# A vision tower with routed experts: two copies moved behind the last scatter, and one copy split over two engines

## What was changed

GpSimd's two scatters of the last tile now come ahead of the two small copies that keep the second-last tile's logits and top two values. For position 0, VectorE copies only the first half of the transposed rows (features 0 to 95, PSUM bank 0), and ScalarE copies the second half (bank 7) after its own wait for the transposes. TensorE waits for ScalarE's half ahead of the first matmul that reads it (m = 0, q = 1). The other positions are copied as before.

```diff
@@ gpsimd
             scatter_rows(LAST - 2)
             scatter_rows(LAST - 1)
+            scatter_rows(LAST)
             keep(LAST - 1)
-            scatter_rows(LAST)
             keep(LAST)
@@ scalar
             overflow(act, spare_tile)
+
+            act.wait_ge(sem("xe_t"), 1)
+            act.activation(xeT[:, 1, 0:WIDTHS[0]], PS[0:HALF, 7, 0:WIDTHS[0]], ACT.Copy).then_inc(sem("xeT_half"), 1)
 
             for k in range(EXPERTS):
@@ tensor, layer1
                     for q in range(2):
+                        if k == 0 and m == 0 and q == 1:
+                            pe.wait_ge(sem("xeT_half"), 1)
                         ins = pe.matmul(PS[:, L1_BANKS[m], 0:W], W1[slot][:, q, m * P:(m + 1) * P], xeT[:, q, 0:W], start=(q == 0), stop=(q == 1))
@@ vector, turned
                 if W <= 2 * P:
                     dve.tensor_copy(xeT[:, :, 0:W], PS[0:HALF, 0, :].rearrange("p (c t) -> p c t", c=2)[:, :, 0:W]).then_inc(sem("xeT"), 1)
+                elif k == 0:
+                    dve.tensor_copy(xeT[:, 0, 0:W], PS[0:HALF, 0, 0:W]).then_inc(sem("xeT"), 1)
                 else:
                     dve.tensor_copy(xeT[:, 0, 0:W], PS[0:HALF, 0, 0:W])
                     dve.tensor_copy(xeT[:, 1, 0:W], PS[0:HALF, 7, 0:W]).then_inc(sem("xeT"), 1)
```

## What the kernel has to compute

```python
def reference(x, cls_tok, tok_w, tok_b, ...):
    h = patchify(x) @ tok_w.T + tok_b                 # 32 images, 64 patches of 32x32, D = 192
    h = concat([cls_tok, h], axis=1)                  # 65 tokens an image
    h = h + attention(layernorm(h)) * rezero          # 12 heads, rotary, sinks, causal
    xt = layernorm(h).reshape(-1, 192)
    scores = softmax(xt @ gate_w.T)                   # 32 experts
    topk_w, topk_idx = top_k(scores, 2)
    topk_w = topk_w / (topk_w.sum(-1) + 1e-20)
    # each token goes through its two experts:
    a = gelu(xt @ W1[e] + b1[e])                      # 192 -> 512
    b = gelu(a @ W2[e] + b2[e])                       # 512 -> 512
    z = b @ W3[e] + b3[e]                             # 512 -> 64
    y = sum over the two of topk_w * (z @ Wl[e] + bl[e])   # 64 -> 192
    return h + y
```

## Baseline

| | before |
|---|---|
| median of 3 runs | 533.56 us (532.93 to 537.29) |
| the profiled execution's own time | 533.0 us |
| its span | 531.2 us |
| TensorE busy | 481.9 us, 91% of the span |
| VectorE, ScalarE, GpSimd busy | 218.2, 231.2, 140.2 us |
| TensorE matmuls of layers 1 and 2 | 77.4 and 163.6 us |
| share of TensorE in the chain that ended last | 70% |

### One profiled run, no edit

One profiled execution on the slowest core, in us unless ns is written; L12 is line 12 of the kernel. 1 busy time (PEld: TensorE's weight loads), 2 busy tenths in 40 slices (PEclk: granted clock), 3 DMA queues, 4 the chain that ended last, 5 costly groups with the idle time before them and its releaser, 6 DMA issues.

```text
span 531.2 us, 11376 instructions
## 1 busy us (share of the span) xinstructions
PE 481.9 (91%) x3913; PEld 417.3 (79%) x3914; DVE 218.2 (41%) x727; ACT 231.2 (44%) x555; POOL 140.2 (26%) x260
## 2 busy tenths in 40 slices
PE   2998987999999998789999999999999999999930
PEld 2987985778787776676677999888899999999920
DVE  5433634787887888720211212112122222222217
ACT  3743624666666654122222333333444444444414
POOL 0000101366676676800201311222221111111110
PEclk9999998999999999879999999999999999999975
DMA  7832793000000000179434666567878999899238
GB/s 246 294 120 85 270 382 120 2 12 22 32 32 22 22 31 26 60 210 280 151 109 150 186 204 201 172 224 207 265 219 251 285 289 272 259 257 309 94 102 275
DMA packets 66474, 89.64 MB, mean 169 GB/s; under 512 B 21750, under 2 KB 35936, under 8 KB 66422
## 3 DMA queue, kind: packets, MB, share of 16 engines
q1 hardware_dynamic: 62278, 80.68, 50.7%
q0 software_dynamic: 3792, 7.42, 4.1%
q10 hardware_dynamic: 352, 0.88, 0.6%
HBM read 70.41 MB, written 18.55 MB: 167 GB/s over the span
## 4 chain that ended last, share of the span: by engine, by line
PE 70%; DVE 4%; DMA 3%; issue 3%; POOL 2%; ACT 0%; POOLq 0%; DVEq 0%; SPq 0%; ACTq 0%
PE PS L1173 28%; PE PS L1163 14%; PE PS L1182 4%; PE PS L789 4%; PE PS L1192 3%; PE PS L964 3%; PE PS L1152 2%; PE PS L980 2%; PE PS L792 2%; PE PS L919 2%; PE PS L933 2%; PE PS L900 2%; DMA results<-arena 1%; DMA W<-results 1%; DMA slots<-row,slu 1%
## 5 line engine op out<-in xcount | busy, mean ns | idle before, releaser
L1173 PE MATMUL PS<-arena,W 128*128 128x128 f32 (+12 forms) x1024 | 163.6, 308 | 0.0
L1173 PEld LDWEIGHTS PS<-arena,W 128*128 128x128 f32 x1024 | 140.1, 191 | 17.3 <-issue 9.6
L772 ACT ACTIVATE arena<-PS,b12s 128x128 f32<-128x128 f32 (+12 forms) x128 | 50.9, 398 | 149.2 <-PE PS L1173 149.2
L589 POOL DMA_INDIRECT results<-arena x48 | 45.8, 954 | 239.5 <-DVE arena L1654 135.8
L1163 PE MATMUL PS<-arena,W 96*128 96x128 f32 (+12 forms) x512 | 77.4, 304 | 0.5 <-DVE arena L1639 0.5
L1163 PEld LDWEIGHTS PS<-arena,W 96*128 96x128 f32 x512 | 69.6, 191 | 5.1 <-issue 0.7
L767 ACT ACTIVATE arena<-PS,b12s 128x128 f32<-128x128 f32 (+12 forms) x128 | 50.9, 398 | 26.5 <-PE PS L1163 19.1
L1645 DVE COPY arena<-PS 64x128 f32<-64x128 f32 (+12 forms) x32 | 10.6, 330 | 112.6 <-PE PS L1182 112.6
L835 PE MATMUL PS<-tokwT,arena 128*128 128x192 f32 x256 | 44.3, 327 | 0.9 <-issue 0.5
L835 PEld LDWEIGHTS PS<-tokwT,arena 128*128 128x128 f32 x256 | 41.2, 190 | 1.4 <-issue 0.8
L1654 DVE COPY arena<-PS 128x192 f32<-128x192 f32 (+1 forms) x32 | 14.1, 439 | 67.1 <-PE PS L1192 67.1
(11 more groups left out here) (259 smaller groups left out, 690.5 us busy)
## 6 DMA issues: line engine op xcount, KB each, us to landing
W<-in_L_ffn_W_dram SPq DMA_DIRECT2D x32, 1024.0 KB, 7.8
W<-in_L_ffn_W_dram SPq DMA_DIRECT2D x32, 384.0 KB, 4.1
slots<-pad SPq DMA_DIRECT2D x1, 9312.0 KB, 29.7
arena<-in_x_dram SPq DMA_DIRECT2D x16, 512.0 KB, 4.3
W<-in_L_ffn_W_dram SPq DMA_DIRECT2D x32, 128.0 KB
W<-results SPq DMA_DIRECT2D x3, 768.0 KB, 6.1
arena<-slots SPq DMA_DIRECT2D x10, 194.0 KB, 2.5
arena<-slots SPq DMA_DIRECT2D x19, 97.0 KB, 4.7
```

What stands on the lines that cost most here:

```text
L589: pool.indirect_dma_start(out=results, out_offset=bass.IndirectOffsetOnAxis(ap=xs[k % 4][0:rows, c, D:D + 1].bitcast(u32), axis=0), in_=yb ...
L772: act.activation(h2b[:, m, 0:W], PS[:, L2_BANKS[m], 0:W], ACT.Gelu, bias=b12s[:, 4 + m, k:k + 1]).then_inc(sem("g2"), 1)
L1173: ins = pe.matmul(PS[:, L2_BANKS[m], 0:W], W2[slot][:, q, m * P:(m + 1) * P], h1b[:, q, 0:W], start=(q == 0), stop=(q == 3))
```

## Expected

The prediction took one chain between routing and experts as the bound: last scatters, landing, rows' load, transposes, copy, layer 1. Earlier scatters (0.2 us) plus the split copy (0.4) took 0.6 us off 533.56, giving 533.0 us, range 532.1 to 534.0.

## Timing with the edit

About level: a run takes 0.44% less time than it did.

The kernel after took 532.33 us (median of 22 runs, 530.24 to 538.48), the kernel before, run beside it, 534.29 us (median of 22). The ratio is 0.9956, with a 95% interval of 0.9938 to 0.9975; of 534.29 us that is 2.4 us less, with 1.3 to 3.3 us as its bounds. One of the 22 runs of the kernel after (538.48 us) was in the slower state and is left out of the ratio, which comes from the comparison of the runs and not from the two medians, whose own difference is 2.0 us. The forecast was 0.6 us less, and its range allowed for 1.5 us less at most. The direction was right, the size was not: the gain is four times the forecast, by the interval two to five and a half times.

A forecast was written before the change was run, and what follows sets the result against it.

The forecast's parts named there:

- Both last scatters, and their landing, come 0.2 us earlier: Between routing and experts: without the copies between them, GpSimd's last two scatters start and land 0.2 us earlier.
- TensorE's warming matmuls end 1.0 us before the rows arrive, so they give way: TensorE ahead of position 0's transposes: the warming matmuls end 1.0 us before the rows, so they allow the earlier start.
- The split of position 0's copy over two engines gives 0.4 us: Start of layer 1: TensorE waits only for VectorE's first half, starting at 234.67 instead of 235.09, 0.4 us earlier.
- The Gelu table: ScalarE at position 0: its 1.28 us load ahead of the copy would stall TensorE, giving about 534.1 us.
- What the start of layer 1 gains should reach the end almost whole: Layer 1 to the last expert: TensorE idles under a microsecond anywhere, so the gain is kept almost whole.

## Looking back

### Why the prediction was wrong in size and right in direction

The main cause of the measured gain, as the traces show it, is one that the prediction did not have: the last scatter lands sooner because it is further ahead of the load of the first expert's W1. With the last scatter 0.23 us earlier, the time from its start to the issue of the load of position 0's rows, which waits for its landing, fell from 4.68 to 3.13 us. With W1 alone moved behind the rows' load, in the kernel before, it was 2.65 us; with the scatters in the new order but held back by two copies into tensors that nobody reads it was 4.45 us. So it is the W1 load, and not the order of GpSimd's work, that holds up the scatter. Of eight traces, all three in which W1 was issued 0.50 us or less after the scatter's start had 4.45 to 4.69 us, all three with 0.71 or 0.72 us had 3.13 to 3.39 us, and both with W1 behind the rows 2.62 and 2.65 us.

The Trainium skill states on its page "DMA: Bandwidth & Descriptors", section "Queues, rings and completion order", that each DMA engine takes turns between its queues packet by packet, and that the write which raises a DMA's semaphore lands only after every earlier write of that engine, across its queues. The traces agree with that: the time from the last scatter's start to the rows' load is 2.65 us with nothing behind it and 4.68 us with another queue's load close behind. No run here shows on which of the 16 engines the last write hung.

Point by point:

- "Both last scatters, and their landing, come 0.2 us earlier" (the pair of copies between them gone). The start did, by 0.23 us (1.36 to 1.13 us after VectorE's cast of the expert ids, the mark ahead of the experts from which both traces are counted). The landing, by the issue of the rows' load that waits for it, came 1.78 us earlier. This is the step that failed: the term of 0.2 us carried the landing over as a fixed flight time, and put the W1 load behind it at nothing. The kernel before showed a reason for doubt, as the scatters' median landing there was 2.5 us and the last one took 4.45.
- "TensorE's warming matmuls end 1.0 us before the rows arrive, so they give way" (40 matmuls without use ahead of the transposes). This held for 0.2 us, not for 1.78. Of the 1.78 us, 1.40 reached the transposes; the rest went behind the 40 warming matmuls. With 30 of them TensorE waited for the rows again, and the transposes came 0.3 us sooner. How much is lost there hangs on the granted clock too: the 40 matmuls took 4.14 us in the trace of the whole change, and 4.41 to 4.45 us in three traces in which the clock came back later after the cast, with the transposes at 8.03 us instead of 7.76. With the clock as in those three, 0.3 us of the 1.40 would be gone.
- The split of position 0's copy over two engines gives 0.4 us: from the transposes to layer 1 it is 2.05 us before, 1.59 us after (0.46 less), and 1.63 us with the split alone. This term was right. ScalarE's copy took 0.45 us and was done before VectorE's.
- The Gelu table: the way to a slower kernel, a table load between the wait and the copy, did not come about. The copy got a load of its own in idle time (227.55), and Gelu's stands behind the copy (231.32 to 232.60). The first Gelu starts 1.43 us after layer 1 in both kernels.
- "What the start of layer 1 gains should reach the end almost whole": of 1.86 us at layer 1, 1.57 us were left at the last expert's fourth layer. The 0.3 us went in one place, at the transposes of a later position 181 us after the cast; with 30 warming matmuls nothing was lost on the way.

The sum from the traces is thus 0.23 for the earlier start, 1.55 for the shorter flight, less 0.38 behind the warming matmuls, and 0.46 for the split: 1.86 us at layer 1, or 1.57 us at the last expert. The measured ratio of 0.9956 with bounds of 1.3 and 3.3 us holds both.

The parts by themselves could not be settled by time: the scatter moved alone had a ratio of 0.9986 (0.9958 to 1.0014), the split alone 1.0016 (0.9990 to 1.0042). By their centres the first is 0.7 us faster and the second 0.9 us slower, which doesn't add up to 2.4 us, though the intervals allow it. What is shown of their shares is shown by traces, one of each kernel. That the earlier landing makes up most of the 2.4 us in time is therefore argued from the traces, and not timed by itself. Whether the whole change gains more in time than the 1.6 to 1.9 us of its trace stays open, since the interval of the ratio is wider than that.

### What to carry to other kernels

A DMA whose landing is waited for has no fixed duration: look at what is issued to the DMA engines within the next microsecond, by any engine, and compare its landing with its like. A critical small transfer can gain more from a head start over a large one than the head start itself: here 0.23 us brought 1.55. But pushing the large one back can cost as much elsewhere: moving W1 behind the rows brought the rows' load 2 us sooner, and made TensorE wait for the next weights, and no gain in time was seen. When a wait is shortened by more than the idle time in front of it, look for the filler work that becomes the next bound.

### What the runs showed of the hardware

From the start of a scatter of 128 rows to the load that waits for its landing it took 4.45 to 4.69 us with a 384 KB load issued 0.17 to 0.50 us behind the start, 3.13 to 3.39 us with it 0.71 to 0.72 us behind, and 2.62 to 2.65 us with none. Nothing was tried between 0.50 and 0.71 us, where most of the difference lies.

The granted TensorE clock falls to its lower level in the routing stage of every run and comes back at different points of the same program. Counted from the cast, it was low from -2.3 to 7.9 us in the kernel before and from -2.8 to 7.5 us in the kernel after. In these two, with the split alone, with two idle copies holding back the last scatters, and in the whole change with 30 warming matmuls, it fell within 0.5 us of the end of the 1.41 us in which TensorE idles ahead of the last tile's rank, and was low for some 10.2 us. In the other three it fell ahead of that idle time and was low for some 13.7 us: with the scatter moved alone from -4.0 to 9.6 us, where it cost 0.9 us at layer 1, and in both kernels with W1 behind the rows from -5.6 us to 8.1 us at most. A second low stretch, ahead of anything that the change touches, is there in some runs only. The window of 86 to 87 us has it in the kernel before, and has full clock in the kernel after (same columns as above):

```profile
86.00:87.00 1.00, 1.00 (x2) 0.46 (x2) 0.00 (x0) 0.08 (x1) 0.00 (x0) 0.50 0.00 0
```

```profile
86.00:87.00 1.00, 1.00 (x5) 0.68 (x4) 0.00 (x0) 0.70 (x2) 0.00 (x0) 1.00 0.00 0
```

The eight traces go by it: the three without it have the cast at 222.2 to 223.0 us, the three with 3.4 us of it at 222.9 to 223.9, and the two with 10.2 us of it at 225.7 and 225.8. It is thus a likely part of the 1.65 us by which the kernel after was ahead before the changed code, and of the 6 us over which the runs of one kernel spread; that was not tried. It is why spans of two single traces should not be subtracted, and why a mark shortly ahead of the change is needed.
